# One stage for routing and experts in layer 0 of an eight-core transformer kernel

### What does this kernel compute?

```python
logits = x @ gate_w.T
scores = softmax(logits)
topk_w, topk_i = top_k(scores, 6)
combine = zeros((T, 32)).at[arange(T)[:, None], topk_i].add(topk_w)
def body(acc, ew):                       # over the 32 experts, 176 wide each
    wg_e, wu_e, wd_e, w_e = ew
    h = silu(x @ wg_e) * (x @ wu_e)
    return acc + h @ wd_e * w_e[:, None], None
shared = silu(x @ swg) * (x @ swu) @ swd  # 352 wide
return routed + shared
```

### Which lines change?

The two stages become one. The shared expert's columns come first, in blocks 0 (96 wide), 1 and 2; they need no routing weight. Their `ups` and `downs` are put between the value chunks, and the routing steps of VectorE between the blocks' products. The loop then runs the 44 routed blocks with the numbers of `Ahead` counted from the first of them, and the tables of these numbers are drawn in to fit. The stages' separate PSUM and SBUF tiles are shared (the turned input and logits lie in `ps_y`, the normed rows in `half`, and `junk` is halved).

```diff
-KEYS_AT = (..., (21, 22, 23, 24, 25), (26, 27, 28, 29, 30), (30, 32, 33, 34, 35), (35, 37, 38, 39, 40))
-MX_AT = (..., (23, 25, 26, 27, 28, 29), (31, 32, 33, 34, 36, 37), (37, 39, 40, 41, 42, 43))
-SUMS_AT, TOTALS_AT = (0, 2, 5, 16, 26, 36), (6, 28, 38)
-TERNARY_AT = (17, 12, 20, 29, 34, 40)
-L2F_LOADS_AT, MX_LOAD_AT = (8, 20, 32), 12
+KEYS_AT = (..., (20, 21, 22, 23, 24), (24, 26, 27, 28, 29), (29, 31, 32, 33, 34), (34, 36, 37, 38, 39))
+MX_AT = (..., (22, 24, 25, 26, 27, 28), (28, 29, 30, 31, 33, 34), (34, 36, 37, 38, 39, 40))
+SUMS_AT, TOTALS_AT = (0, 2, 5, 14, 24, 34), (6, 26, 36)
+TERNARY_AT = (17, 12, 20, 27, 32, 38)
+L2F_LOADS_AT, MX_LOAD_AT = (9, 19, 31), 11
...
-        with Stage(nc, "l0f_route") as st:
+        with Stage(nc, "l0f") as st:
...
                     for i in range(RING):
                         load_weights(sp, i)
                     ahead.load(sp)
+                    for i in range(RING, GROUPS):
+                        sp.wait_ge(down_made, (i - RING + 1) * GROUP)
+                        load_weights(sp, i)
+                        ahead.sync(sp, (i - RING + 1) * GROUP - SHARED)
...
 # TensorE, after the logits
-                    for i in LOTS[2]:
-                        ahead.project_values(pe, ps_values, i)
+                    ups(0)
+                    values(3)
+                    ups(1)
+                    values(4)
+                    downs(0)
+                    ups(2)
+                    values(5)
+                    downs(1)
+                    values(6)
+                    values(7)
                     pe.wait_ge(parts_made, 1)
                     for n in range(NT):
                         ins = nc.tensor.transpose(ps_t[:, n, :], parts[:, n].rearrange("p a e -> p (a e)"), identb[:])
                     ins.then_inc(turned, 1)
+                    downs(2)
+                    ups(SHARED)
+                    for b in range(SHARED, NB):
+                        if b + 1 < NB:
+                            ups(b + 1)
+                        ahead.tensor(pe, b - SHARED)
+                        downs(b)
...
 # ScalarE, after the exponential
-                    for i in LOTS[2]:
-                        ahead.copy_values(act, ps_values, i)
+                    silu(0)
+                    values(3)
+                    silu(1)
+                    values(4)
+                    silu(2)
+                    for i in range(5, V_CHUNKS):
+                        values(i)
                     act.wait_ge(turned, 1)
-                    nc.scalar.copy(weightT[:].rearrange("e (n t) -> e n t", t=P), ps_t[:]).then_inc(copied, 1)
-                    act.wait_ge(copied, 1)
+                    nc.scalar.copy(weightT[:].rearrange("e (n t) -> e n t", t=P), ps_t).then_inc(copied, 1)
+                    for b in range(SHARED, NB):
+                        silu(b)
+                        ahead.scalar(act, b - SHARED)
...
 # VectorE: hidden(b) is the two products of a block
                     for n in range(NT):
                         nc.vector.max(best[:, n, :], p[:, n, :]).then_inc(found, 1)
+                    hidden(0)
                     dve.wait_ge(found, NT)
...
                     link(tt(eq[:], p[:], sixth, ALU.is_equal))
+                    hidden(1)
...
                     split_in_three(nc, link, rest[:], *(parts[:, :, part, :] for part in range(PARTS)))
                     dve.sem_inc(parts_made, 1)
+                    hidden(2)
+                    for b in range(SHARED, NB):
+                        hidden(b)
+                        ahead.vector(dve, b - SHARED)
```

More of the change, by code:

```diff
@@ L572 @@
 ROUND_VALUES_AT = (0, 11)
-KEYS_AT = ((1, 2, 3, 4, 5), (6, 7, 8, 9, 10), (9, 12, 13, 14, 15), (15, 17, 18, 19, 20), (21, 22, 23, 24, 25), (26, 27, 28, 29, 30), (30, 32, 33, 34, 35), (35, 37, 38, 39, 40))
-MX_AT = ((0, 4, 5, 6, 7, 8), (8, 10, 12, 13, 14, 15), (17, 18, 19, 20, 21, 22), (23, 25, 26, 27, 28, 29), (31, 32, 33, 34, 36, 37), (37, 39, 40, 41, 42, 43))
-SUMS_AT, TOTALS_AT = (0, 2, 5, 16, 26, 36), (6, 28, 38)
-TERNARY_AT = (17, 12, 20, 29, 34, 40)
-L2F_LOADS_AT, MX_LOAD_AT = (8, 20, 32), 12
+KEYS_AT = ((1, 2, 3, 4, 5), (6, 7, 8, 9, 10), (9, 12, 13, 14, 15), (15, 17, 18, 19, 20), (20, 21, 22, 23, 24), (24, 26, 27, 28, 29), (29, 31, 32, 33, 34), (34, 36, 37, 38, 39))
+MX_AT = ((0, 4, 5, 6, 7, 8), (8, 10, 12, 13, 14, 15), (17, 18, 19, 20, 21, 22), (22, 24, 25, 26, 27, 28), (28, 29, 30, 31, 33, 34), (34, 36, 37, 38, 39, 40))
+SUMS_AT, TOTALS_AT = (0, 2, 5, 14, 24, 34), (6, 26, 36)
+TERNARY_AT = (17, 12, 20, 27, 32, 38)
+L2F_LOADS_AT, MX_LOAD_AT = (9, 19, 31), 11
 KEY_LAG, MX_LAG = 3, 3
@@ L604, in __init__ @@
         self.parts = sb("k_parts", [P, NT, L2_HEADS, L2_BASE], BF16)
-        self.junk = sb("junk", [P, SUM_PIECES, T_KEYS // SUM_PIECES], BF16)
+        self.junk = sb("junk", [P, SUM_PIECES // 2, T_KEYS // SUM_PIECES], BF16)
         self.shifts = sb("shifts", [P, 2])
@@ L805, in magnitude @@
             part = w[:, i // each, i % each * width:(i % each + 1) * width]
-            ins = self.nc.scalar.activation(self.junk[:, i, 0:width], part, ACT.Abs, accum_out=self.sums[:, i, j:j + 1])
+            ins = self.nc.scalar.activation(self.junk[:, i % (SUM_PIECES // 2), 0:width], part, ACT.Abs, accum_out=self.sums[:, i, j:j + 1])
         ins.then_inc(g["summed"], 1)
@@ L945, in l0_ffn @@
     NB = -(-TOTAL // P)
-    RB = ROUTED // P
-    assert RB * P == ROUTED
+    SHARED = NB - ROUTED // P
+    FIRST = TOTAL - (NB - 1) * P
+    assert ROUTED % P == 0
     GROUPS = -(-NB // GROUP)
@@ L950, in l0_ffn @@
     PARTS, SLOT = 3, E
-    rows = [min(P, TOTAL - b * P) for b in range(NB)]
+    rows = [FIRST] + [P] * (NB - 1)
+    starts = [0] + [FIRST + b * P for b in range(NB)]
     X, HT, ident, identb = env.X, env.HT, env.ident, env.identb
@@ L961, in load_weights @@
         def load_weights(sp, i):
-            first, last = i * GROUP * P, min((i + 1) * GROUP * P, TOTAL)
+            first, last = starts[i * GROUP], starts[min((i + 1) * GROUP, NB)]
             sp.dma_start(up[:, i % RING, :, 0:last - first], a["l0f_up"][:, :, first:last]).then_inc(loaded[i % RING], 16)
[L964 to L968, removed]
+            part = rows[i * GROUP] % P
+            if part:
+                sp.dma_start(down[0:part, i % RING, 0, :], a["l0f_down"][first:first + part, :]).then_inc(loaded[i % RING], 16)
+            full = (last - first - part) // P
+            sp.dma_start(down[:, i % RING, GROUP - full if part else 0:GROUP if part else full, :],
+                         a["l0f_down"][first + part:last, :].rearrange("(r p) d -> p r d", p=P)).then_inc(loaded[i % RING], 16)
         def loads(i):
-            ends = [min((j + 1) * GROUP * P, TOTAL) for j in range(i % RING, i + 1, RING)]
-            return sum(1 + (end % (GROUP * P) == 0 or end % (GROUP * P) >= P) + (end % P > 0) for end in ends)
-        with Stage(nc, "l0f_route") as st:
+            return sum(2 + (rows[j * GROUP] % P > 0) for j in range(i % RING, i + 1, RING))
+        with Stage(nc, "l0f") as st:
             norm = RowNorm(st, "norm")
-            h = st.sb("h", [P, NT, D])
+            half, hid = (st.sb(s, [P, DEPTH, T]) for s in ("half", "hid"))
+            h = half[:].rearrange("p a t -> p (a t)").rearrange("p (n d) -> p n d", d=D)
             gateT = st.sb("gateT", [P, KD, E])
@@ L983, in l0_ffn @@
             top, total, inv, more = (st.sb(s, [P, NT]) for s in ("top", "total", "inv", "more"))
[L984 to L988, removed]
+            ps_g, ps_u, ps_y = st.ps("ps_g", [P, DEPTH, 512]), st.ps("ps_u", [P, DEPTH, 2, T]), st.ps("ps_y", [P, NT, D])
+            ahead.banks(st)
+            ps_x, ps_l = ps_y[:].rearrange("p n d -> p (n d)").rearrange("p (k n t) -> p k n t", k=KD, n=NT), ps_y[:, :, 0:E]
+            ps_values, ps_t = ahead.ps, ahead.ps_t[0:PARTS * SLOT, 0:NT, :]
+            names = ("gate_loaded", "h_made", "x_turned", "x_copied", "l_made", "step", "exp_made", "found", "one_made", "parts_made", "turned", "copied",
+                     "g_made", "up_made", "silu_made", "half_made", "hid_made", "down_made", "added")
+            (gate_loaded, h_made, x_turned, x_copied, l_made, step, exp_made, found, one_made, parts_made, turned, copied,
+             g_made, up_made, silu_made, half_made, hid_made, down_made, added) = (st.sem(s) for s in names)
             wide = lambda v: v.unsqueeze(2).to_broadcast([P, NT, E])
@@ L1005, in _, with ups, downs @@
                 def _(pe):
-                    for i in LOTS[0]:
-                        ahead.project_values(pe, ps_values, i)
+                    def ups(b):
+                        i, j = divmod(b, GROUP)
+                        r, s = rows[b], b % DEPTH
+                        at = starts[b] - starts[i * GROUP]
+                        if j == 0:
+                            pe.wait_ge(loaded[i % RING], 16 * loads(i))
+                        if b >= DEPTH:
+                            pe.wait_ge(hid_made, b - DEPTH + 1)
```

(110 more changed lines are left out.)

### Where does the old version spend its time?

One profiled execution on the slowest core, in us unless ns is written; L12 is line 12 of the kernel. 1 busy time (PEld: TensorE's weight loads), 2 busy tenths in 40 slices (PEclk: granted clock), 3 DMA queues, 4 the chain that ended last, 5 costly groups with the idle time before them and its releaser, 6 DMA issues. The chain is left out here.

```text
span 778.5 us, 10865 instructions; the slowest of 8 cores (768.1 to 778.5 us)
## 1 busy us (share of the span) xinstructions
PE 605.6 (78%) x3704; PEld 433.4 (56%) x3704; DVE 532.3 (68%) x1216; ACT 396.4 (51%) x830; POOL 73.0 (9%) x132
## 2 busy tenths in 40 slices
PE   1799999868799899978755887888888865286633
PEld 1588888734687678867524763444444442145511
DVE  5578888733589988967383145788888856747386
ACT  6478777614443875545322226777777761113221
POOL 1122222110000000000100010111111110000000
PEclk9999999879999999999965797555555555569975
DMA  8303322049443464360300710000000001000000
GB/s 234 132 2 118 126 83 83 0 107 285 119 124 132 128 184 122 83 176 16 82 0 1 234 42 0 1 2 1 1 1 1 2 2 61 0 0 2 0 0 14
DMA packets 35494, 52.52 MB, mean 67 GB/s; under 512 B 5392, under 2 KB 31088, under 8 KB 34288
## 3 DMA queue, kind: packets, MB, share of 16 engines
q1 hardware_dynamic: 35440, 51.83, 22.8%
HBM read 51.57 MB, written 0.26 MB: 67 GB/s over the span
## 5 line engine op out<-in xcount | busy, mean ns | idle before, releaser
L1934 ACT ACTIVATE l2x_e<-l2x_ps_s,l2x_shift,l2x_q_scale 128x1024 f32<-128x1024 f32 x64 | 77.3, 1209 | 32.0 <-POOL l2x_shift L1885 32.0
L1955 DVE TENSOR_REDUCE l2x_top<-l2x_ps_s 128x1 f32<-128x1024 f32 x64 | 78.1, 1223 | 21.3 <-PE l2x_ps_s L1895 12.4
L1895 PE MATMUL l2x_ps_s<-KT,l2x_QT 64*128 64x512 bf16 x128 | 64.9, 611 | 22.0 <-ACT l2x_e L1934 20.1
L1906 PE MATMUL l2x_ps_t<-identb,l2x_r 128*128 128x128 bf16 x512 | 65.6, 310 | 2.9 <-DVE l2x_r L1962 2.5
L1906 PEld LDWEIGHTS l2x_ps_t<-identb,l2x_r 128*128 128x128 bf16 x512 | 49.4, 140 | 30.1 <-DVE l2x_r L1962 30.1
L1119 PE MATMUL l0f_ps_y<-l0f_down,l0f_hid 128*128 128x256 f32 (+1 forms) x188 | 51.3, 395 | 14.7 <-DVE l0f_hid L1152 14.2
L313 PE MATMUL l0x_ps<-l0x_w_buf,l0x_xs 128*128 128x256 f32 (+1 forms) x256 | 50.9, 343 | 9.2 <-ACT l0x_xs L442 9.0
L1962 DVE TENSOR_SCALAR l2x_r<-l2x_e 128x1024 bf16<-128x1024 f32 x64 | 44.1, 688 | 14.0 <-ACT l2x_e L1934 14.0
L1107 PE MATMUL l0f_ps_g<-HT,l0f_up 128*128 128x256 f32 (+1 forms) x188 | 51.1, 396 | 2.9 <-PEq L990 2.9
L1107 PE MATMUL l0f_ps_u<-HT,l0f_up 128*128 128x256 f32 (+1 forms) x188 | 50.1, 390 | 0.0
L313 PEld LDWEIGHTS l0x_ps<-l0x_w_buf,l0x_xs 128*128 128x128 f32 x256 | 41.4, 199 | 14.6 <-issue 6.3
(11 more groups left out here) (474 smaller groups left out, 1233.5 us busy)
## 6 DMA issues: line engine op xcount, KB each, us to landing
l0f_up<-in_l0f_up SPq DMA_DIRECT2D x23, 512.0 KB, 5.1
l0x_w_buf<-in_l_w SPq DMA_DIRECT2D x8, 1024.0 KB, 4.9
l0f_down<-in_l0f_down SPq DMA_DIRECT2D x23, 256.0 KB, 6.2
l0x_p_buf<-in_l_p SPq DMA_DIRECT2D x8, 512.0 KB, 5.8
l3x_wo<-in_l3x_o SPq DMA_DIRECT2D x1, 2048.0 KB, 13.9
CT<-in_ctxT SPq DMA_DIRECT2D x1, 1792.0 KB, 22.4
l1f_up<-in_l1f_upT SPq DMA_DIRECT2D x1, 1024.0 KB, 12.4
l1f_up<-in_l1f_gateT SPq DMA_DIRECT2D x1, 1024.0 KB, 14.0
```

The source lines that it names most:

```text
L1895: ins = nc.tensor.matmul(ps_s[:, i % SLOTS, c * 512:(c + 1) * 512], QT[rows, h // PAIR, n * P:(n + 1) * P], KT[rows, h // PAIR, keys:keys ...
L1906: ins = nc.tensor.transpose(ps_t[:, c, :], r[:, i // 2 % DEPTH, t * P:(t + 1) * P], identb[:])
L1934: nc.scalar.activation(e[:, m % DEPTH, half(j)], ps_s[:, (2 * m + j) % SLOTS, :], ACT.Exp, scale=q_scale[:, n, h:h + 1], bias=shift[:, m % ...
L1955: nc.vector.tensor_reduce(top[:, m % DEPTH, j:j + 1], ps_s[:, i % SLOTS, :], AX.X, ALU.max).then_inc(topped, 1)
```

### What were the times without the change?

| | |
|---|---|
| two runs | 782.71 and 799.34 us, median 791.03 |
| profiled execution | 780.53 us, span of the slowest core 778.5 us |
| spans of the eight cores | 768.1 to 778.5 us |
| TensorE busy | 605.6 us (78%) |
| VectorE busy | 532.3 us (68%) |
| ScalarE busy | 396.4 us (51%) |
| routing stage | about 164 to 188 us of the span |
| block loop | 189.8 to 378 us of the span |

### What was predicted before the run?

TensorE's order of work was taken to set the end. Three blocks (8.1 us) plus slow matmuls (about 1.5 us) less 1 us gave a gain of 8.6 us, from 780.5 and 782.7 us to 773 us, range 765 to 784.

### What happened to the run time?

New time over old: 1.0203, so slower.

The changed kernel takes 802.69 us (median of 11 runs, 795.26 to 836.16) beside 783.87 us for the kernel before (median of 10 runs); the ratio is 1.0203, 95% interval 1.0161 to 1.0244. It is slower by about 16 us. Ratios here are taken over undisturbed runs only, so they need not equal the ratio of the medians.

A forecast was written before the change was run, and what follows sets the result against it.

The forecast's parts named there:

- The boundary and the three blocks: Stage boundary before the expert loop: it goes, and at 204 us the kernel is three blocks ahead, 8.1 us.
- The slow matmuls: TensorE behind the wait for in_L_ffn_w_gate: about 1.5 us of slow matmuls go if TensorE does not stop.
- The step that failed: Expert loop: preparation packed into 44 blocks in place of 47, VectorE with little room; 1 us taken off the gain.
- The way it could end slower: Expert loop: load holds back weight ring, or VectorE limits; 5 us or more in three spots, 788 us; over 2% slower: 0.09.

### Why was the prediction wrong?

The main cause of the slowdown is the packing of the preparation for later layers (keys, weight rounding, their turns and loads) from 47 into 44 steps, not the merge of the stages. Put into the kernel before, without any merge, the packed step numbers gave a ratio of 1.0200; the merge with the old step numbers gave 0.9924, some 6 us faster. The whole change gave 1.0203. (A turn is a transposition on TensorE; a step lasts from the second VectorE product of one routed block to that of the next.)

**The boundary and the three blocks.** It was said that the shared blocks would be done by the time the loop reaches the transfer it waits for, so that the kernel is three blocks ahead, worth 3 x 2.70 = 8.1 us. This was right in the changed kernel. At routed block 2 both kernels stand at about the same time (205.4 and 206.6 us, medians), and the stretch behind the last routed block fell from 12.45 to 3.6 us, 8.85 less. With the old step numbers it fell only to 7.0 us, because the last turns then run behind the loop.

**The slow matmuls.** Another 1.5 us was to come from matmuls at the low clock after the wait. No run shows it. At block 2 the changed kernel is 1.2 us later, and the medians of all kernels, merged or not, lie between 205.1 and 207.4 us, so that a term of this size cannot be read there. It came from one core, whose 6.62 us wait for the transfer was the second longest of eight (on the others 0 to 7.8 us); a slow gate product behind that wait stood on two of the eight cores before, and on one after.

**The step that failed.** The prediction took "1 us off" for the preparation being packed into 44 blocks in place of 47, with the argument that VectorE had little room. The packed steps 19 to 43 took 106.35 us where they had taken 87.85. It was priced as load on an engine, and it was a matter of order. VectorE's busy time in that stretch hardly rose (77.65 to 79.17 us, one core of each kernel); its idle time rose from 9.4 to 26.3 us, and TensorE's from 3.8 to 18.7. VectorE's waits for ScalarE's silu rose from 3.3 to 12.6 us, its wait for a turn from 1.8 to 6.4, and TensorE's waits for VectorE's products from 3.6 to 14.2.

The blocks' buffers are two deep, which lets the engines run only about one step apart, so a step lasts about as long as its slower side or longer. With the old numbers the heavy steps of VectorE mostly met heavy steps of TensorE, with the new ones mostly not. An estimate from the traces of core 0: lay VectorE's work behind each block beside TensorE's work from the end of that block's down product to the end of the next, and add up the larger of the two. Steps 19 to 43 then come to 88.7 us before (measured 87.8) and 97.7 after (measured 105.4). So the pairing makes about 9 of the 17.7 us on this core. The rest would be waits inside a step, which are shown in single places only: the new numbers put a key unit one step ahead of the turn that it waits for (4.71 us of VectorE and then 4.21 of TensorE in one step, with only the keys packed). They also put the end of one rounding unit into the step of the next one's beginning (3.1 us of VectorE ahead of a block's product). By the ratios, packing the keys alone cost about 12 us and the rounding alone about 6. Moving the turns that the key unit waits for one step earlier took 6.3 us off that step, of which 2.5 were saved; part came back at a wait for ScalarE two steps later. Which of ScalarE's own moved steps delay the silu was not tried.

**The way it could end slower.** The prediction named a preparation load that holds back the ring of expert weights, or denser steps that make VectorE the limit, at 5 us or more in three spots, 788 us. The first came: the shared blocks in front had shifted the pairs of weights, and the pair that routed block 19 needs stood behind the load. It cost step 18 to 19 7.35 us in the median (7.4 to 14.75), of which TensorE's own wait was 2.1 to 5.6 us on the cores; with the load two steps later it was gone on all cores, and the ratio was 1.0142. The second came in another form: the denser steps cost the 18.5 us above, but VectorE did not become the limit, it waited more. A slower end had been named as the other side and given 9 chances in 100, though the numbers of every step were in the diff and could have been laid beside the old ones.

The Trainium skill, in the section "Optimization Strategy" of "Perfetto Trace Analysis", says that stretches with different busiest engines may gain by being interleaved. The runs agree for the merge (0.9924). They also show that the order of the work beside the loop can cost more than that gains (1.0200 with the packed numbers alone).

### What carries over to other kernels?

Work that is tied to step numbers beside a main loop has two costs: its busy time, and its place against the other engines' steps. Before a table is moved, go through every wait between engines and compare on which step its producer stood with where it stands now; a consumer one step ahead of its producer stops both engines once. Change the structure and the table in separate runs: here the first was a gain (0.9924) and the second hid it.

### What was not expected of the hardware?

The wait for the pair of expert weights behind a 1 MB load was not alike on the cores of one run: TensorE's wait was 2.1 or 2.2 us on three cores and 4.6 to 5.6 us on five, though all issue the same transfers. A wait can also cost more than its length, by TensorE's clock. On core 0 of the changed kernel:

```profile
291.79 1.03 PE L1032 MATMUL l0f_ps_g<-HT,l0f_up 128*128 128x256 f32 x4
...
296.57 1.50 PE L1049 MATMUL l0f_ps_y<-l0f_down,l0f_hid 128*128 128x256 f32 x4 [2.33 <-DVE l0f_hid L1134]
...
297.86 1.91 PE L1032 MATMUL l0f_ps_g<-HT,l0f_up 128*128 128x256 f32 x4
```

and two windows of the same core (columns as the earlier trace rows):

```profile
294.00:296.50 2.50, 0.24 (x5) 0.07 (x2) 2.40 (x5) 2.22 (x3) 0.00 (x0) 1.00 0.87 298
```

```profile
297.20:300.50 3.30, 3.30 (x10) 2.59 (x9) 0.00 (x0) 0.00 (x0) 0.00 (x0) 0.50 0.00 0
```

The gate product after a wait of 2.33 us took 1.91 us, where the one of the step before took 1.03. The granted clock was 1.00 (2.4 GHz) while TensorE was busy for 0.24 of 2.5 us, and then 0.50 (1.2 GHz) from 297.2 to 300.5 us. Over steps 19 to 43 the granted clock was 0.95 to 0.98 on the eight cores, with TensorE busy 86.2 to 89.9 us. In the kernel before it was 0.98 to 1.00, with 82.1 to 82.9 us.
